# Two of eight chunks of the time convolution's first tap: from ScalarE through PSUM to VectorE's multiply-and-add

## The chip, the cores and the metric

The kernel runs on one core of one Trainium2 chip. The metric is the time of one execution on the device in microseconds (us), as the median of three runs. The profile is one further execution, recorded by the hardware; its times are measured from the start of its span.

## What is computed

Two layers of the same form run over `x` of 4 sequences, 512 time steps and 128 x 64 = 8192 features, all in fp32. Each layer is a linear-attention block, then a convolution over frequency, then the convolution over time that this change touches, then a feed-forward block; each is added to `x`. The part that matters, for one layer:

```python
xn = layernorm(x.reshape(b, t, d), ln_time_g, ln_time_b)
to = lax.conv_general_dilated(swapaxes(xn, 1, 2), time_W, (1,), [(KS - 1, 0)], feature_group_count=d)   # KS = 3, one filter per feature
to = layernorm(swapaxes(to + time_b, 1, 2), time_ln_g, time_ln_b)
x = x + to.reshape(b, t, f, h)
```

With `z` the normalised `x` without its gain and offset, the convolution is, for each feature, `to[t] = a2*z[t] + a1*z[t-1] + a0*z[t-2] + constant`. The three factors are columns of the tile `tap`. In the kernel's words the term with `a1` is the first tap.

## The kernel before

**Tiles.** A tile is 128 consecutive time steps of one sequence, so a layer has 16 tiles and the program 32. The 8192 features lie as 64 chunks of 128 partitions; a chunk of a tile is 128 partitions x 128 time steps. A group is `GC` = 8 chunks (128 x 1024 elements), and a tile has `NG` = 8 groups. The whole tile `x` stays in SBUF as `xt`, the result of the time convolution as `to`. The attention's projections of the next tile are worked on by TensorE (`project_next`, L764) in the waits of the present tile.

**The order.** Each engine has its own hand-written program, and semaphores join them. A tile runs through stages: attention added and the frequency convolution; statistics of `x` (Gram products on TensorE, a few small VectorE instructions, a power on GpSimd, a broadcast by TensorE); the time convolution; statistics of `to` in the same way; normalising `to`, adding it, and the feed-forward block. The two statistics need all 64 chunks, so no stage overlaps the one after its statistics, but for the projections.

**The time-convolution stage**, with groups counted 0 to 7:

- GpSimd subtracts the mean from the groups 1 to 7 (L292), each into one of the three slots of `z`. Group s of 3 and above waits for VectorE to have finished group s-3 (`to_done`).
- VectorE scales a group by the reciprocal deviation (L606), which posts `z_ready`.
- ScalarE takes the group's chunks in turn (L353 to L358): one ACTIVATE writes `a2*z + constant` into `to` (it stands on the helper's line, L314), one writes the first tap `a1*z` shifted by one step into PSUM (`tap_ps`, L354). After the eighth chunk's second instruction it posts `z_used` and saves the last two steps of `z` (L357). It begins group s only when VectorE has finished group s-2.
- VectorE, in one round of its loop (L598 to L620), scales group s and then finishes group g = s-1: it waits for `z_used`, adds the first tap of all eight chunks out of PSUM (L613, one instruction of 128 x 1016), adds what the previous tile left for the first two steps (L614), and adds the last tap chunk by chunk (L617, eight multiply-and-adds `scalar_tensor_tensor` of 128 x 126 with `z` and `to` in SBUF and the factor as one column). The last posts `to_done`.
- TensorE takes the Gram products of a finished group (L681, L682) and then some chunks of the next tile's projection (L696, L697). When group 7 is done, its Gram products, the statistics and the next stage follow.

The loop of VectorE, in short:

```python
dve.wait_ge(centred_done, ...); v.tensor_tensor(z[s], z[s], rstd, ALU.mult)            # L605, L606
dve.wait_ge(z_used, zs(1, g))                                                           # L610
link(v.tensor_tensor(tg[:, :, 1:T], tg[:, :, 1:T], tap_ps[:, g % 2, :, 1:T], ALU.add))  # L613
v.tensor_tensor(tg[:, :, 0:2], tg[:, :, 0:2], head[:, cs, :], ALU.add)                  # L614
for i in range(GC): v.scalar_tensor_tensor(tg[:, i, 2:T], z[..., 0:T - 2], a0, ...)     # L617
```

Of the kernel before, what the change touches and what calls it, by code (L numbers as in the profile page):

```python
# [20 lines left out]
ALU = mybir.AluOpType  # L21
ACT = mybir.ActivationFunctionType
# [7 lines left out]
T = 128  # L30
# [3 lines left out]
GC = 8  # L34
NG = CH // GC
HC = GC // 2
NH = CH // HC
NU = 2 * NH
QC = 16
# [15 lines left out]
def build(nc, x_in, out, weights):  # L55
# [3 lines left out]
    with ExitStack() as ctx:  # L59
        def sb(name, shape, dtype=F32):  # L60
            return ctx.enter_context(nc.sbuf_tensor(name, shape, dtype))
# [13 lines left out]
        z = sb("z", [P, 3, GC, T])  # L75
        mid = sb("mid", [P, 4, 2, HC * T])
        vec = sb("vec", [P, 4, CH])
        tap = sb("tap", [P, 4, CH])
# [26 lines left out]
        fo = mid[:, 0, :, :]  # L105
        vecp = z[:, 0, 0:HC + 1, :].rearrange("p a (b c) -> p (a b) c", c=CH)

# [6 lines left out]
        tap_ps = pf.rearrange("p s a (c t) -> p s (a c) t", t=T)  # L114
# [46 lines left out]
        def tile_loop(eng, body):  # L161

            with eng.Fori(0, BATCH) as b:
                for k in range(TPB):
                    body(k, b * TPB + k, b)
# [3 lines left out]
        def _(sp):  # L169
# [25 lines left out]
            def tile(source, target, layer, n, own, for_xt, after, after2=None):  # L195
# [10 lines left out]
                for q in range(NQ):  # L206
                    sp.wait_ge(x4_done, it * NH + (q + 1) * (QC // HC))
                    sp.dma_start(piece(target, own, q), xt[:, q * QC:(q + 1) * QC, 1:T + 1]).then_inc(stored[q], 16)
# [93 lines left out]
        @block.scalar  # L302
        def _(act):
            def halves(s):

                return [(0, HC, 1), (HC, GC, 2)] if s == 0 else [(0, GC, s + 2)]

            def affine(dst, it, phase, s, scale, bias, also=None, part=None, slot=None):

                for i0, i1, count in halves(s) if part is None else [(*part, s + 2)]:  # L310
                    act.wait_ge(z_ready, (it * 3 + phase) * ZS + count)
                    for i in range(i0, i1):
                        c = GC * s + i
                        last = nc.scalar.activation(dst(i), z[:, s % 2 if slot is None else slot, i, :], ACT.Identity,  # L314
                                                    bias=bias[:, c:c + 1], scale=scale[:, c:c + 1])
                        if also is not None:
                            last = also(i)
                    if part is None or i1 == GC:
                        last.then_inc(z_used, 1)

            with act.Fori(0, LAYERS) as layer:

                act.wait_ge(w_loaded, (layer + 1) * (N_W_LOADS * 16))
                nc.scalar.activation(cols[0:STATE, 5:6], cols[0:STATE, 4:5], ACT.Exp).then_inc(prep_act, 1)
                act.wait_ge(prep_act, layer * 2 + 1)
                nc.scalar.activation(cols[0:STATE, 6:7], cols[0:STATE, 5:6], ACT.Exp, scale=-1.0).then_inc(prep_act, 1)

                def gate(ib):

                    act.wait_ge(gate_in, ib + 1)  # L330
                    nc.scalar.activation(rr, rr, ACT.Tanh, scale=0.5).then_inc(gate_done, 1)

                gate(layer * (TILES + 1))

                def tile(k, n, b):
                    it = layer * TILES + n

                    for s in range(NG + 2):
                        if s < NG:
                            affine(lambda i: to[:, 1 + GC * s + i, 1:T + 1], it, 0, s, vec[:, G2], vec[:, B2])  # L340
                        for j in (2 * s - 3, 2 * s - 2):
                            if 0 <= j < NH:
                                act.wait_ge(conv_done, it * NH + (j + 1))
                                if j >= 2:
                                    act.wait_ge(x2_done, it * NH + (j - 1))
                                nc.scalar.activation(fo[:, j % 2, :], conv_ps[:, j % 2, :], ACT.Gelu_apprx_tanh,  # L346
                                                     bias=cols[:, 0:1]).then_inc(fo_done, 1)

                    for s in range(NG):

                        if s >= 2:
                            act.wait_ge(to_done, it * NG + (s - 1))
                        affine(lambda i: to[:, 1 + GC * s + i, 1:T + 1], it, 1, s, tap[:, 2], tap[:, 3],  # L353
                               lambda i: nc.scalar.activation(tap_ps[:, s % 2, i, 1:T], z[:, s % 3, i, 0:T - 1],  # L354
                                                              ACT.Identity, scale=tap[:, 1, GC * s + i:GC * s + i + 1]),
                               slot=s % 3)
                        nc.scalar.activation(ulast[:, GC * s:GC * (s + 1), :], z[:, s % 3, :, T - 2:T],  # L357
                                             ACT.Identity).then_inc(u_saved, 1)  # L358

                    for s in range(NG + 2):  # L360
                        if s < 2:
                            affine(lambda i: z[:, s % 2, i, :], it, 2, s, vec[:, G4], vec[:, B4])
                        if s >= 2:
                            for u in range(4 * (s - 2), 4 * (s - 1)):
                                act.wait_ge(up_done, it * NU + (u + 1))

                                if u >= 4:
                                    act.wait_ge(down_done, it * NU + (u - 3))
                                nc.scalar.activation(mid[:, u % 4], pf[:, u % 2], ACT.Gelu_apprx_tanh,  # L369
                                                     bias=cols[:, 1 + u % 2:2 + u % 2]).then_inc(mid_done, 1)  # L370
                                if u % 2 == 0 and s < NG:
                                    affine(lambda i: z[:, s % 2, i, :], it, 2, s, vec[:, G4], vec[:, B4],
                                           part=(u // 2 % 2 * HC, (u // 2 % 2 + 1) * HC))
                        if s == 4:
                            gate(layer * (TILES + 1) + n + 1)
                tile_loop(act, tile)


        @block.vector
        def _(dve):  # L380
            v = nc.vector
# [4 lines left out]
            with dve.Fori(0, LAYERS) as layer:  # L386
# [25 lines left out]
                for k in range(3):  # L412
# [3 lines left out]
                                            op0=ALU.mult, op1=ALU.mult))  # L416
                prep(v.scalar_tensor_tensor(out=head0[:, :, 1], in0=vecp[:, W0], scalar=-1.0, in1=vecp[:, B3],
                                            op0=ALU.mult, op1=ALU.mult))
# [113 lines left out]
                def tile(k, n, b):  # L532
# [6 lines left out]
                    link = chain_from(start, batch_steps)  # L539
# [34 lines left out]
                    for s in range(NG + 3):  # L574
# [12 lines left out]
                        for j in (2 * (s - 1) - 3, 2 * (s - 1) - 2):  # L587
                            if 0 <= j < NH:
                                dve.wait_ge(fo_done, it * NH + (j + 1))
# [8 lines left out]
                    for s in range(NG + 1):  # L598
                        g = s - 1
                        if s < NG:  # L600
                            if s == 0:
                                dve.wait_ge(z_used, zs(0, NG - 2))
                                normalise_first(x, 0, ln)
                            else:
                                dve.wait_ge(centred_done, it * (NG - 1) + s)  # L605
                                v.tensor_tensor(z[:, s % 3], z[:, s % 3],  # L606
                                                rows[:, 0:T].unsqueeze(1).to_broadcast([P, GC, T]),
                                                ALU.mult).then_inc(z_ready, 1)
                        if g >= 0:
                            dve.wait_ge(z_used, zs(1, g))  # L610
                            cs = slice(GC * g, GC * (g + 1))
                            tg = to[:, 1 + GC * g:1 + GC * (g + 1), 1:T + 1]
                            link(v.tensor_tensor(tg[:, :, 1:T], tg[:, :, 1:T], tap_ps[:, g % 2, :, 1:T], ALU.add))  # L613
                            v.tensor_tensor(tg[:, :, 0:2], tg[:, :, 0:2], head[:, cs, :], ALU.add).then_inc(head_used, 1)  # L614
                            for i in range(GC):
                                c = GC * g + i
                                last = v.scalar_tensor_tensor(  # L617
                                    out=tg[:, i, 2:T], in0=z[:, g % 3, i, 0:T - 2], scalar=tap[:, 0, c:c + 1],
                                    in1=tg[:, i, 2:T], op0=ALU.mult, op1=ALU.add)
                            last.then_inc(to_done, 1)  # L620
# [31 lines left out]
                    for t in range(NH + 3):  # L652
                        g = t // 2 + 2
# [244 lines left out]
```

## Time and profile before

| | |
|---|---|
| median of 3 runs | 6573.41 us (6569.29 to 6575.0) |
| the profiled execution's own time | 6569.18 us |
| its span | 6567.1 us |
| TensorE's granted clock, mean share of full speed | 0.952 |
| busy share of the span: TensorE, ScalarE, VectorE, GpSimd | 87%, 68%, 66%, 11% |
| DMA, mean | 67 GB/s |

A busy share is a mean over stages that have different limits. A stage's own rows, in order of time, say which engine ends last in it. In the rows of the profile the engines are PE (TensorE), ACT (ScalarE), DVE (VectorE) and POOL (GpSimd); a row names the line, the engine, the operation, the tile written and the tiles read, the shape (partitions x elements) and the count.

### The profile page before, as it was taken

To read this page: it belongs to the slowest core of one execution; us is meant where nothing else is said; L and a number is where in the kernel's file an instruction comes from. 1 tells how busy PE (TensorE), PEld (TensorE's weight loads), DVE (VectorE), ACT (ScalarE), POOL (GpSimd) and SP (SyncE) were. 2 spreads that over 40 slices of the span, in tenths; PEclk is the share of its full clock that TensorE was granted. 3 is DMA by queue.
4 is the path that set the end of the run, shared out by engine and by line. 5 is a ranking of instruction groups with operands and counts; after the bars stand their busy time and mean duration, and the time that the engine had idled before them with its cause. 6 is when DMAs were issued, how large, how long until landed. Compare 5 with 4: busy or idle time off the path is not lost.

```text
span 6567.1 us, 132361 instructions
## 1 busy us (share of the span) xinstructions
PE 5687.3 (87%) x49916; PEld 3182.1 (48%) x49916; DVE 4315.7 (66%) x7639; ACT 4446.9 (68%) x10040; POOL 697.8 (11%) x375
## 2 busy tenths in 40 slices
PE   7888888888898888898888888898888888888988
PEld 5445444545444555444464545444455444454444
DVE  3667666676667676666647676667676666766676
ACT  2776667776767776667727776767766677767676
POOL 0111100111101111101101111101111001111011
PEclk9999999999999999999999999999999999999999
DMA  4221222211222212222232212222212222112221
GB/s 134 78 59 51 60 72 71 78 52 52 66 66 77 69 48 61 63 72 78 85 89 77 70 48 64 60 71 78 61 51 61 69 72 78 52 53 65 69 74 40
DMA packets 306991, 442.40 MB, mean 67 GB/s; under 512 B 8352, under 2 KB 271008, under 8 KB 271264
## 3 DMA queue, kind: packets, MB, share of 16 engines
q1 hardware_dynamic: 306336, 433.62, 22.9%
q8 instruction: 416, 6.82, 0.4%
q14 instruction: 239, 1.96, 0.1%
HBM read 299.38 MB, written 134.22 MB: 66 GB/s over the span
## 4 chain that ended last, share of the span: by engine, by line
issue 80%; ACT 10%; DVE 5%; POOL 3%; PE 1%; POOLq 0%; DVEq 0%; ACTq 0%
ACT to L314 6%; ACT pf L354 4%; POOL z L292 2%; DVE z L606 2%; DVE to L617 1%; POOL stat L278 1%; DVE z L551 1%; DVE to L613 1%; PE py L834 0%; PE pf L824 0%; DVE z L558 0%; PE pg L706 0%; DVE rows L570 0%; ACT rows_b L357 0%; DVE diag L457 0%
## 5 line engine op out<-in xcount | busy, mean ns | idle before, releaser
L369 ACT ACTIVATE mid<-pf,cols 128x1024 f32<-128x1024 f32 x1024 | 1119.0, 1106 | 331.8 <-PE pf L824 314.6
L314 ACT ACTIVATE to<-z,vec 128x128 f32<-128x128 f32 x2048 | 816.9, 482 | 775.7 <-DVE z L558 775.7
L314 ACT ACTIVATE to<-z,tap 128x128 f32<-128x128 f32 x2048 | 987.1, 482 | 258.4 <-DVE z L558 203.2
L824 PE MATMUL pf<-xt,w_up 64*128 64x512 f32 x4096 | 1091.2, 627 | 77.1 <-ACT mid L369 77.1
L314 ACT ACTIVATE z<-z,vec 128x128 f32<-128x128 f32 x2048 | 836.6, 483 | 370.8 <-DVE z L558 366.4
L834 PE MATMUL py<-mid,w_down 128*64 128x512 f32 x4096 | 1001.6, 610 | 0.0
L696 PE MATMUL pa<-xa,w_proj 128*128 128x128 f32 x4352 | 948.0, 301 | 15.6 <-issue 9.8
L697 PE MATMUL pa<-xa,w_proj 128*128 128x128 f32 x4352 | 890.5, 288 | 0.0
L681 PE MATMUL pg<-to 128*64 128x65 f32 x4096 | 366.1, 256 | 507.4 <-DVE to L617 507.0
L785 PE MATMUL pf<-to,w_main 128*128 128x512 f32 x1024 | 588.8, 657 | 216.2 <-ACT mid L346 135.2
L696 PEld LDWEIGHTS pa<-xa,w_proj 128*128 128x128 f32 x4352 | 715.8, 205 | 79.6 <-issue 41.1
L354 ACT ACTIVATE pf<-z,tap 128x127 f32<-128x127 f32 x2048 | 718.0, 351 | 0.0
L697 PEld LDWEIGHTS pa<-xa,w_proj 128*128 128x128 f32 x4352 | 711.4, 205 | 0.0
L292 POOL TENSOR_TENSOR z<-xt,rows 128x1024 f32<-128x1024 f32 x224 | 623.3, 2788 | 616.3 <-DVE to L617 470.7
L824 PEld LDWEIGHTS pf<-xt,w_up 64*128 64x128 f32 x4096 | 347.6, 186 | 700.4 <-ACT mid L369 362.9
L278 POOL TENSOR_TENSOR stat<-stat 128x1 f32<-128x1 f32 x132 | 72.5, 549 | 5232.8 <-DVE stat L453 5232.8
L681 PEld LDWEIGHTS pg<-to 128*64 128x64 f32 x4096 | 327.0, 167 | 541.4 <-DVE to L617 335.5
L581 DVE TENSOR_TENSOR xt<-xt,pf 128x1024 f32<-128x1024 f32 x256 | 312.1, 1219 | 421.4 <-PE pf L750 418.9
L834 PEld LDWEIGHTS py<-mid,w_down 128*64 128x64 f32 x4096 | 250.1, 137 | 670.0 <-issue 518.5
L788 PE MATMUL pf<-to,w_edge 64*64 64x512 f32 x1024 | 559.6, 627 | 0.0
L786 PE MATMUL pf<-to,w_edge 64*64 64x512 f32 x1024 | 559.5, 627 | 0.0
L617 DVE SCALAR_TENSOR_TENSOR to<-z,tap,to 128x126 f32<-128x126 f32 x2048 | 555.7, 345 | 0.0
(120 smaller groups left out, 8339.9 us busy)
## 6 DMA issues: line engine op xcount, KB each, us to landing
xa<-x_dram SPq DMA_DIRECT2D x68, 1024.0 KB, 6.3
xa<-x_mid_dram SPq DMA_DIRECT2D x68, 1024.0 KB, 6.2
xt<-x_dram SPq DMA_DIRECT2D x64, 1024.0 KB, 6.3
x_mid_dram<-xt SPq DMA_DIRECT2D x64, 1024.0 KB, 5.1
xt<-x_mid_dram SPq DMA_DIRECT2D x64, 1024.0 KB, 6.3
out_dram<-xt SPq DMA_DIRECT2D x64, 1024.0 KB, 5.1
w_proj<-w_proj_dram SPq DMA_DIRECT2D x8, 2072.0 KB, 14.6
w_out<-w_out_dram SPq DMA_DIRECT2D x2, 2048.0 KB, 11.6
```

The lines of the kernel that those rows point to most:

```text
L292: nc.gpsimd.tensor_tensor(z[:, s % 3, :, :], xt[:, GC * s:GC * (s + 1), 1:T + 1], mean, ALU.subtract).then_inc(centred_done, 1)
L314: last = nc.scalar.activation(dst(i), z[:, s % 2 if slot is None else slot, i, :], ACT.Identity, bias=bias[:, c:c + 1], scale=scale[:, c:c ...
L354: lambda i: nc.scalar.activation(tap_ps[:, s % 2, i, 1:T], z[:, s % 3, i, 0:T - 1], ACT.Identity, scale=tap[:, 1, GC * s + i:GC * s + i + 1]),
L369: nc.scalar.activation(mid[:, u % 4], pf[:, u % 2], ACT.Gelu_apprx_tanh, bias=cols[:, 1 + u % 2:2 + u % 2]).then_inc(mid_done, 1)
L617: last = v.scalar_tensor_tensor(out=tg[:, i, 2:T], in0=z[:, g % 3, i, 0:T - 2], scalar=tap[:, 0, c:c + 1], in1=tg[:, i, 2:T], op0=ALU.mult ...
L681: mm(bank[0:H, at:at + H + 1], x[:, c, 1:H + 1], x[:, c, 0:H + 1], start=first, stop=last, **more)
L696: mm(pa[:, 0:T], w_proj[:, c, 0:P], xc, start=c == 0, stop=c == CH - 1, skip_group_check=True)
L697: mm(pa[:, T:2 * T], w_proj[:, c, P:2 * P], xc, start=False, stop=c == CH - 1, skip_group_check=True)
L785: mm(conv_ps[:, j % 2, :], w_main[:, :], to[:, c:c + HC, 1:T + 1], start=True, stop=False)
L788: mm(conv_ps[HID:P, j % 2, :], w_edge[0:HID, :], to[0:HID, c + 1:c + HC + 1, 1:T + 1], start=False, stop=True).then_inc(conv_done, 1)
L824: last = mm(pf[:, u % 2, par, :], w_up[own, k * P:(k + 1) * P], xt[own, HC * j:HC * (j + 1), 1:T + 1], start=True, stop=True)
L834: last = mm(py[HID * par:HID * (par + 1), j % 2, :], w_down[:, k, :], mid[:, u % 4, par, :], start=k == 0, stop=k == 1)
```

## The change

A constant `AC` = 6 is added. ScalarE writes the first tap into PSUM for the chunks 0 to 5 of a group alone; `z_used` is posted by the last instruction of the group, which is now the one that writes `to` for chunk 7. VectorE, after its wait for `z_used`, runs two more multiply-and-adds, one each for the chunks 6 and 7, which read `z` and `to` in SBUF; the add out of PSUM that follows takes six chunks (128 x 762 elements). No wait, no DMA and no buffer is added or taken away.

```diff
+AC = GC - 2
...
                         if also is not None:
-                            last = also(i)
+                            last = also(i) or last
...
+                        def first_tap(i):
+                            return nc.scalar.activation(tap_ps[:, s % 2, i, 1:T], z[:, s % 3, i, 0:T - 1],
+                                                        ACT.Identity, scale=tap[:, 1, GC * s + i:GC * s + i + 1])
+
                         affine(lambda i: to[:, 1 + GC * s + i, 1:T + 1], it, 1, s, tap[:, 2], tap[:, 3],
-                               lambda i: nc.scalar.activation(tap_ps[:, s % 2, i, 1:T], z[:, s % 3, i, 0:T - 1],
-                                                              ACT.Identity, scale=tap[:, 1, GC * s + i:GC * s + i + 1]),
-                               slot=s % 3)
+                               lambda i: first_tap(i) if i < AC else None, slot=s % 3)
...
-                            link(v.tensor_tensor(tg[:, :, 1:T], tg[:, :, 1:T], tap_ps[:, g % 2, :, 1:T], ALU.add))
+                            for i in range(AC, GC):
+                                c = GC * g + i
+                                v.scalar_tensor_tensor(out=tg[:, i, 1:T], in0=z[:, g % 3, i, 0:T - 1],
+                                                       scalar=tap[:, 1, c:c + 1], in1=tg[:, i, 1:T],
+                                                       op0=ALU.mult, op1=ALU.add)
+                            link(v.tensor_tensor(tg[:, 0:AC, 1:T], tg[:, 0:AC, 1:T], tap_ps[:, g % 2, 0:AC, 1:T], ALU.add))
```

## Rows read from the trace of the kernel before

**Rows 1.** The page: engines; chain by line; costliest groups (busy us, mean ns).

```profile
PE 5687.3 (87%) x49916; PEld 3182.1 (48%) x49916; DVE 4315.7 (66%) x7639; ACT 4446.9 (68%) x10040; POOL 697.8 (11%) x375
...
ACT to L314 6%; ACT pf L354 4%; POOL z L292 2%; DVE z L606 2%; DVE to L617 1%; POOL stat L278 1%; DVE z L551 1%; DVE to L613 1%; PE py L834 0%; PE pf L824 0%; DVE z L558 0%; PE pg L706 0%; DVE rows L570 0%; ACT rows_b L357 0%; DVE diag L457 0%
...
L314 ACT ACTIVATE to<-z,tap 128x128 f32<-128x128 f32 x2048 | 987.1, 482 | 258.4 <-DVE z L558 203.2
...
L354 ACT ACTIVATE pf<-z,tap 128x127 f32<-128x127 f32 x2048 | 718.0, 351 | 0.0
```

**Rows 2.** Who waited for whom, whole run: us in total, times, longest us.

```profile
PE pg L681 <- DVE to L617: 507.0, 230, 6.3
POOL z L292 <- DVE to L617: 470.7, 160, 4.7
...
DVE to L613 <- ACT pf L354: 235.4, 224, 2.0
...
DVE z L606 <- POOL z L292: 76.4, 32, 2.4
```

**Rows 3.** Timeline of ScalarE, one tile's time-convolution stage: start us, us, what.

```profile
1571.17 0.49 ACT L314 ACTIVATE to<-z,tap 128x128 f32<-128x128 f32 x1 [1.72 <-DVE z L606]
...
1576.70 0.48 ACT L314 ACTIVATE to<-z,tap 128x128 f32<-128x128 f32 x1
...
1582.11 0.20 ACT L357 ACTIVATE rows_b<-z 128x16 f32<-128x16 f32 x1
1582.21 0.48 ACT L314 ACTIVATE to<-z,tap 128x128 f32<-128x128 f32 x1
...
1620.12 3.44 ACT L314 ACTIVATE z<-z,vec 128x128 f32<-128x128 f32 x8 [10.23 <-DVE z L558]
```

**Rows 4.** Timeline of VectorE, the same stage.

```profile
1564.88 0.69 DVE L558 TENSOR_TENSOR z<-z,rows 128x512 f32<-128x512 f32 x1
1567.96 3.18 DVE L606 TENSOR_TENSOR z<-z,rows 128x1024 f32<-128x1024 f32 x1 [2.38 <-POOL z L292]
...
1574.47 1.22 DVE L606 TENSOR_TENSOR z<-z,rows 128x1024 f32<-128x1024 f32 x1
...
1582.20 1.22 DVE L613 TENSOR_TENSOR to<-to,pf 128x1016 f32<-128x1016 f32 x1 [0.87 <-ACT pf L354]
1583.45 0.18 DVE L614 TENSOR_TENSOR to<-to,head 128x16 f32<-128x16 f32 x1
1583.54 2.17 DVE L617 SCALAR_TENSOR_TENSOR to<-z,tap,to 128x126 f32<-128x126 f32 x8
1585.63 1.22 DVE L606 TENSOR_TENSOR z<-z,rows 128x1024 f32<-128x1024 f32 x1
...
1611.12 2.17 DVE L617 SCALAR_TENSOR_TENSOR to<-z,tap,to 128x126 f32<-128x126 f32 x8
...
1614.55 0.23 DVE L439 SCALAR_TENSOR_TENSOR pg<-pg,ident_half 128x64 f32<-128x64 f32 x1 [0.34 <-PE pg L682]
```

**Rows 5.** Timeline of GpSimd, the same stage.

```profile
1565.74 4.31 POOL L292 TENSOR_TENSOR z<-xt,rows 128x1024 f32<-128x1024 f32 x2 [4.55 <-DVE z L558]
1574.70 3.03 POOL L292 TENSOR_TENSOR z<-xt,rows 128x1024 f32<-128x1024 f32 x1 [4.65 <-DVE to L617]
1580.34 3.03 POOL L292 TENSOR_TENSOR z<-xt,rows 128x1024 f32<-128x1024 f32 x1 [2.61 <-DVE to L617]
```

**Rows 6.** Windows: PE, PEld, DVE, ACT, POOL busy us (x), PEclk, DMA share, GB/s.

```profile
1571.00:1577.00 6.00, 2.31 (x34) 2.20 (x34) 4.97 (x13) 5.83 (x18) 2.30 (x1) 0.56 0.00 0
1577.00:1610.00 33.00, 23.86 (x352) 21.84 (x352) 26.43 (x66) 32.90 (x102) 12.87 (x5) 0.87 0.12 34
1610.00:1620.00 10.00, 8.94 (x122) 8.18 (x122) 6.98 (x25) 0.00 (x0) 0.55 (x1) 1.00 0.26 70
```

**Rows 7.** Timeline of TensorE, first and last group's Gram products, and the broadcast.

```profile
1574.85 0.32 PE L681 MATMUL pg<-to 128*64 128x65 f32 x1
...
1613.46 0.22 PE L681 MATMUL pg<-to 128*64 128x65 f32 x1
...
1614.43 0.49 PE L696 MATMUL pa<-xa,w_proj 128*128 128x128 f32 x2
...
1617.94 0.70 PE L706 MATMUL pg<-diag,ones 128*128 128x256 f32 x2
```

## The prediction

> **What bounds the kernel now.** I read the page first, then the chain of waits, the table of waits, and one tile's time-convolution stage in order of time on ScalarE, VectorE and GpSimd. On the page TensorE is busiest, but the chain that ended last runs, where it names work, through L314 and L354, ScalarE's two instructions per chunk of the stage that changes [rows 1]. So the stage has to be read by itself.
>
> In it ScalarE hardly pauses: of 33 us it is busy 32.90 [rows 6], and a group begins every 5.51 us (1576.70 to 1582.21) [rows 3]. Eight pairs L314/L354 take 1582.11 - 1576.70 = 5.41, or 0.676 a pair; the saving of the last steps adds 0.10. VectorE's work for one group, from the start of L613 to the end of the next L606, is 1582.20 to 1586.85 = 4.65 us, and then it waits 0.87 us for ScalarE [rows 4]. That wait comes 224 times, seven a tile, 235.4 us in all [rows 2]. ScalarE therefore sets the pace, and VectorE has 0.87 us to spare.
>
> GpSimd has a place in the same cycle. A subtraction L292 takes 4.31/2 = 2.155 us when nothing is in its way. In the steady groups it shows 3.03 [rows 5]: it starts at 1574.70, behind the start of L606 at 1574.47, and ends 1577.73 - 1575.69 = 2.04 us after L606 ends [rows 4, 5]. The other way round, L606 at 1567.96 finds the second of two subtractions running (until 1570.05) and takes 3.18 instead of 1.22: again its whole work comes after the other's end. So GpSimd's subtraction and a VectorE instruction with two inputs in SBUF do not run side by side; one stands still. L613 reads PSUM and `to`, and it keeps its 1.22 us at 1582.20 while GpSimd still works (1580.34 + 3.03 = 1583.37). L614, with two SBUF inputs, starts at 1583.45, just when GpSimd has ended. Today the subtraction's 2.04 us lie wholly under VectorE's 0.87 us wait and L613.
>
> The stage's end is on the path: TensorE's Gram products wait for L617 [rows 2], VectorE for those at 1614.55 [rows 4], and ScalarE idles 10.23 us until 1620.12 [rows 3]. What the stage gains or loses, the tile gains or loses, 32 times.
>
> **The change part by part.**
>
> *ScalarE.* Two of eight L354 go, 512 in all. An L314 that follows an L314 starts (3.44 - 0.48)/7 = 0.423 us after it [rows 3]. A group's pace becomes 5.51 - 2 x 0.676 + 2 x 0.423 = 5.00 us, and from its start to its last instruction's end 6 x 0.676 + 0.423 + 0.48 = 4.96.
>
> *VectorE.* A multiply-and-add of 126 elements has a single duration of 0.35 and a pitch of (2.17 - 0.35)/7 = 0.26 us [rows 4]; two of 127 cost 0.52. The PSUM add loses 254 elements at (1.22 - 0.69)/512 = 0.00104 us: 0.265. Net +0.255: 4.65 becomes 4.905, and back to back (L606 end 1571.14 to 1575.69, 4.55) 4.805. Were that all, VectorE would still fit into 5.00.
>
> *The port between VectorE and GpSimd.* The new instructions stand right after L606 and have `z` and `to` in SBUF, the same two kinds of input as L606 and L614; L613, which needed no second SBUF input, moves behind them. In five groups a tile (1 to 5) a subtraction is held behind L606 and starts when L606 ends. No row shows a multiply-and-add beside a subtraction. The bounds: nothing, if it runs beside it as L613 does, and 2.04 us a group, if it is held as L606 was. I take 2.04, since L606 is the nearer row, with two SBUF inputs as well.
>
> With it, on this tile: L606 of group 2 ends at 1571.14 + 4.805 = 1575.945. ScalarE ends group 1 only at 1571.17 + 4.96 = 1576.13, so VectorE pauses and GpSimd certainly gets in. From there each of five groups takes 2.04 + 4.905 = 6.945: L606 of group 7 ends at 1575.945 + 34.725 = 1610.67. ScalarE's group 7 ends at 1610.70 + 4.96 = 1615.66; VectorE starts on it at 1615.69 and needs L613's start to L617's end, 1585.71 - 1582.20 = 3.51, plus 0.255. The stage ends at 1619.45, where it ended at 1611.12 + 2.17 = 1613.29. That is +6.16 us a tile and +197 us in 32, on the profiled execution's 6569.2 (span 6567.1 and 2.1 around it): 6766. The runs' median lies 4.2 us above that execution; I forecast 6770.
>
> The Trainium skill ("SBUF — State Buffer", section "Who interferes with whom") says that GpSimd and a VectorE instruction with two SBUF inputs share a port as an exclusive lock: whichever issued first keeps it for its whole instruction, and the second is blocked. The trace agrees with its 3.18 and 3.03. By that rule the subtraction, issued 1 us before the new instruction, goes first, and the sum is the 6766 above; by the row of L613 alone it would be the 6462 below.
>
> *TensorE's clock.* Gaps in TensorE's work cost speed here: 0.56 is granted at the stage's start, where it had idled, 0.87 in the middle, 1.00 at the end [rows 6]; Gram products take 0.32 against 0.22 [rows 7]. Longer groups make longer gaps. Inside the stage TensorE has time for this. Behind it, the path holds the last Gram products and five chunks of projection to the broadcast (1613.46 to 1617.94, 4.5 us); at half speed at most +4.5 us a tile. Groups 6 and 7 will be 5 us apart, as now, so I take nothing, and up to 1.3 us a tile (40 us) for the range.
>
> **The rivals.**
>
> *VectorE keeps the port.* L606 and the new instructions queue with no pause in groups 2 to 5, since ScalarE is then ahead. An instruction starts about 0.08 us before the one in front ends (L606 at 1585.63, L617 until 1585.71), so a held subtraction may not get in until L613, which does not need the port. Then L614 is held: 0.53 for the two, 2.04 for the subtraction, and 1583.45 to 1586.85 = 3.40 for the rest, 5.97 a group. Group 1 still takes 6.945. L606 of group 7 ends at 1575.945 + 6.945 + 4 x 5.97 = 1606.77, the stage at 1606.80 + 4.96 + 3.795 = 1615.56: +2.27 a tile, +73, 6642. For it speaks the overlap; against it that no row shows a queue of VectorE passing a subtraction that already waits.
>
> *No hold: faster.* If a multiply-and-add reads beside GpSimd as L613 does, ScalarE keeps the pace at 5.00. Its group 7 starts at 1571.17 + 6 x 5.00 = 1601.17; the stage ends 4.96 + 3.795 later, 1609.93, -3.36 a tile, -107, 6462. It decides if the new instructions cost under about 0.6 us a group together. The 0.87 us wait speaks for it; L606 at 3.18 against it. The Trainium skill's advice ("ScalarE: Activation LUTs", "Rules for kernel authors") to do multiplications and additions on VectorE rather than ScalarE would lead here.
>
> *The clock at the end.* The forecast plus half speed on the 4.5 us: up to +144, 6910. The 1.00 at 1610 to 1620 speaks against it.
>
> **How the numbers follow.** Forecast 0.57; VectorE keeps the port 0.24; no hold 0.13; clock 0.03; a mix that ends within 0.2% 0.03. About 0.2% (13 us) is what a measurement of this kernel can tell from no change. The forecast's own range is 6735 to 6840 (the 2.04 a tenth off either way is 33, and the clock's 40 above). The range takes in the second case, 6625 to 6840, and leaves out the fast case and the tails. Slower 0.57 + 0.24 + 0.03 = 0.84, same 0.03, faster 0.13.
>
> **What would show it.** In the timeline of VectorE the first new multiply-and-add of the groups 1 to 5 lasts about 2.3 us and ends after the subtraction; L606's period there is 6.9, against 5.5. L292 stays near 3.03. If VectorE keeps the port, the new ones last 0.35, L614 grows to over 1 us and L292 to some 3.5. If there is no hold, VectorE still waits for ScalarE and L606 comes every 5.0 us. ScalarE in the forecast idles about 2 us a group, waiting for L606. The forecast is wrong if both new instructions stay at 0.35 us with a subtraction beside them.

## The result, and the profile after

The changed kernel takes 6737.16 us (median of 4 runs, 6730.53 to 6740.43) against 6571.35 us before (median of 4 runs): a ratio of 1.0253, 95% interval 1.0235 to 1.0271. It is slower by 2.5%. Its profiled execution took 6740.43 us, 171.25 more than that of before.

In the page of the changed kernel the chain by line and the costliest groups (busy us, mean ns | idle before) read:

```profile
DVE to L618 4%; DVE to L625 4%; DVE z L609 3%; POOL z L293 2%; DVE to L621 2%; ACT to L315 2%; POOL stat L279 1%; DVE z L554 1%; ACT pf L355 1%; PE py L842 0%; PE pf L832 0%; DVE z L561 0%; PE pg L714 0%; DVE rows L573 0%; DVE diag L460 0%
...
L315 ACT ACTIVATE to<-z,tap 128x128 f32<-128x128 f32 x2048 | 962.0, 482 | 545.3 <-DVE z L609 342.1
```

L618 is the new multiply-and-add, L621 the PSUM add, L622 the head's add, L625 the last tap, L609 the scaling, L293 GpSimd's subtraction; L315 and L355 are ScalarE's two instructions. The chain that [rows 1] had on ScalarE's L314 and L354 is now on VectorE, with L618 first. ScalarE waits for the scaling, 342.1 us in all, where VectorE had waited for ScalarE [rows 2].

The groups of VectorE by shape, and below the groups 1 to 3 and the last two of one tile in VectorE's timeline (start us, us):

```profile
L625 DVE SCALAR_TENSOR_TENSOR to<-z,tap,to 128x126 f32<-128x126 f32 x2048 | 555.6, 345 | 0.0
L618 DVE SCALAR_TENSOR_TENSOR to<-z,tap,to 128x127 f32<-128x127 f32 x512 | 455.8, 930 | 48.5 <-ACT to L315 48.5
```

```profile
1612.89 1.22 DVE L609 TENSOR_TENSOR z<-z,rows 128x1024 f32<-128x1024 f32 x1
1614.30 2.27 DVE L618 SCALAR_TENSOR_TENSOR to<-z,tap,to 128x127 f32<-128x127 f32 x2 [0.19 <-ACT to L315]
...
1619.63 1.22 DVE L609 TENSOR_TENSOR z<-z,rows 128x1024 f32<-128x1024 f32 x1
1620.77 2.55 DVE L618 SCALAR_TENSOR_TENSOR to<-z,tap,to 128x127 f32<-128x127 f32 x2
1623.23 0.94 DVE L621 TENSOR_TENSOR to<-to,pf 128x762 f32<-128x762 f32 x1
1624.21 0.18 DVE L622 TENSOR_TENSOR to<-to,head 128x16 f32<-128x16 f32 x1
1624.30 2.17 DVE L625 SCALAR_TENSOR_TENSOR to<-z,tap,to 128x126 f32<-128x126 f32 x8
1626.38 1.22 DVE L609 TENSOR_TENSOR z<-z,rows 128x1024 f32<-128x1024 f32 x1
1627.52 2.54 DVE L618 SCALAR_TENSOR_TENSOR to<-z,tap,to 128x127 f32<-128x127 f32 x2
...
1647.74 0.61 DVE L618 SCALAR_TENSOR_TENSOR to<-z,tap,to 128x127 f32<-128x127 f32 x2
...
1652.83 0.61 DVE L618 SCALAR_TENSOR_TENSOR to<-z,tap,to 128x127 f32<-128x127 f32 x2 [1.32 <-ACT to L315]
```

GpSimd's timeline at the same place, then the first instruction of three groups in ScalarE's:

```profile
1619.87 3.03 POOL L293 TENSOR_TENSOR z<-xt,rows 128x1024 f32<-128x1024 f32 x1 [3.71 <-DVE to L625]
1626.62 3.03 POOL L293 TENSOR_TENSOR z<-xt,rows 128x1024 f32<-128x1024 f32 x1 [3.71 <-DVE to L625]
```

```profile
1609.33 0.49 ACT L315 ACTIVATE to<-z,tap 128x128 f32<-128x128 f32 x1 [2.31 <-DVE z L609]
...
1614.27 0.48 ACT L315 ACTIVATE to<-z,tap 128x128 f32<-128x128 f32 x1
...
1620.89 0.49 ACT L315 ACTIVATE to<-z,tap 128x128 f32<-128x128 f32 x1 [1.59 <-DVE z L609]
```

L618 has the shape of L625 but for one element, and its mean is 930 ns against 345. The mean hides two kinds. In the last two groups, where no subtraction runs, the pair takes 0.61, in the very last one behind a wait for ScalarE. Beside a subtraction it takes 2.55: it starts at 1620.77, the subtraction ends at 1619.87 + 3.03 = 1622.90, and the pair ends at 1623.32. A group comes every 6.75 us (1619.63 to 1626.38), against 5.51 before. The subtraction itself still shows the 3.03 of [rows 5], and L609 its 1.22: the loss is on the new instruction alone. The scaling's period, as a mean over 32 tiles, is 6.74 us in five intervals, 4.81 in the first.

From here on the stage is counted from the end of a tile's first scaling to the start of the head's update (L624 before). Summed from the trace's times it is 42.08 us before and 47.22 after: 32 x 5.14 = 164 of the profiled execution's 171. The rest of the tiles, from that update to the end of the next tile's first scaling, took 4955 us before and 4959 after. Summed from the trace's clock records, TensorE ran at the lower of its two levels (1.2 instead of 2.4 GHz) for 637 us before and 865 after; 496 and 719 of these lie in the stage, 122 and 120 in the rest.

### The profile page after: what moved, and what is told of

Same layout as the page of the kernel before. It is cut to its first block, busy times and chain, and to the rows that moved or that the text cites. A ratio compares the mean times of both kernels' runs of the same rounds, so it can differ in the third digit from the quotient of the medians.

```text
span 6738.4 us, 132361 instructions
## 1 busy us (share of the span) xinstructions
PE 5770.6 (86%) x49916; PEld 3256.2 (48%) x49916; DVE 4667.6 (69%) x8151; ACT 4315.0 (64%) x9528; POOL 697.4 (10%) x375
## 4 chain that ended last, share of the span: by engine, by line
issue 79%; DVE 14%; POOL 3%; ACT 2%; PE 2%; POOLq 0%; DVEq 0%; ACTq 0%
DVE to L618 4%; DVE to L625 4%; DVE z L609 3%; POOL z L293 2%; DVE to L621 2%; ACT to L315 2%; POOL stat L279 1%; DVE z L554 1%; ACT pf L355 1%; PE py L842 0%; PE pf L832 0%; DVE z L561 0%; PE pg L714 0%; DVE rows L573 0%; DVE diag L460 0%
## 5 line engine op out<-in xcount | busy, mean ns | idle before, releaser
L315 ACT ACTIVATE to<-z,tap 128x128 f32<-128x128 f32 x2048 | 962.0, 482 | 545.3 <-DVE z L609 342.1
L315 ACT ACTIVATE to<-z,vec 128x128 f32<-128x128 f32 x2048 | 816.9, 482 | 764.1 <-DVE z L561 764.1
L315 ACT ACTIVATE z<-z,vec 128x128 f32<-128x128 f32 x2048 | 836.3, 482 | 381.4 <-DVE z L561 377.0
L704 PE MATMUL pa<-xa,w_proj 128*128 128x128 f32 x4352 | 987.2, 312 | 17.7 <-issue 11.9
L705 PE MATMUL pa<-xa,w_proj 128*128 128x128 f32 x4352 | 924.8, 297 | 0.5 <-issue 0.5
L704 PEld LDWEIGHTS pa<-xa,w_proj 128*128 128x128 f32 x4352 | 750.0, 215 | 83.4 <-issue 43.0
L705 PEld LDWEIGHTS pa<-xa,w_proj 128*128 128x128 f32 x4352 | 746.2, 215 | 0.0
L293 POOL TENSOR_TENSOR z<-xt,rows 128x1024 f32<-128x1024 f32 x224 | 622.9, 2787 | 777.7 <-DVE to L625 632.1
L625 DVE SCALAR_TENSOR_TENSOR to<-z,tap,to 128x126 f32<-128x126 f32 x2048 | 555.6, 345 | 0.0
L645 DVE SCALAR_TENSOR_TENSOR xt<-py,cols,xt 128x512 f32<-128x512 f32 x512 | 382.6, 747 | 225.7 <-PE py L842 223.2
```

The source lines that it names most:

```text
L293: nc.gpsimd.tensor_tensor(z[:, s % 3, :, :], xt[:, GC * s:GC * (s + 1), 1:T + 1], mean, ALU.subtract).then_inc(centred_done, 1)
L625: last = v.scalar_tensor_tensor(out=tg[:, i, 2:T], in0=z[:, g % 3, i, 0:T - 2], scalar=tap[:, 0, c:c + 1], in1=tg[:, i, 2:T], op0=ALU.mult ...
L704: mm(pa[:, 0:T], w_proj[:, c, 0:P], xc, start=c == 0, stop=c == CH - 1, skip_group_check=True)
L705: mm(pa[:, T:2 * T], w_proj[:, c, P:2 * P], xc, start=False, stop=c == CH - 1, skip_group_check=True)
```

## The experiments

The theory: a subtraction that waits gets the port at the end of VectorE's scaling, and the next VectorE instruction with two inputs in SBUF stands still until it is over. The first rival: the new instruction is slow of itself (it reads what ScalarE has just written, behind a wait). All experiments start from the changed kernel, and their edits are shown shortened. Each ratio is to the kernel before as it ran beside them: 6568.79 us beside the first four, 6562.87 on another chip beside the last three.

**The PSUM add first.**

```diff
+ v.tensor_tensor(tg[:, 0:AC, 1:T], tg[:, 0:AC, 1:T], tap_ps[:, g % 2, 0:AC, 1:T], ALU.add)
  for i in range(AC, GC): last = v.scalar_tensor_tensor(...)
- link(v.tensor_tensor(tg[:, 0:AC, 1:T], ...))
+ link(last)
```

> The changed kernel with its PSUM add put ahead of the two new multiply-and-adds. Theory (GpSimd's waiting subtraction takes the port when L606 ends, and the next VectorE instruction with two SBUF inputs stands still until it is over): the PSUM add, 0.97 us, now runs under the subtraction, so of the 1.93 us hold 0.96 is left; a group every 5.78 us instead of 6.74, stage 42.5 us instead of 47.3, 6582 us. Rival (the first multiply-and-add is slow of itself, for the wait on ScalarE or the data just written): nothing changes, 6737 us.

Measured: 6570.24 us, ratio to before 0.9999 (0.9989 to 1.0008). VectorE's timeline, with the add on L616 and the new pair on L619, and then GpSimd's:

```profile
1585.75 1.22 DVE L609 TENSOR_TENSOR z<-z,rows 128x1024 f32<-128x1024 f32 x1
1586.89 0.94 DVE L616 TENSOR_TENSOR to<-to,pf 128x762 f32<-128x762 f32 x1
1587.74 1.68 DVE L619 SCALAR_TENSOR_TENSOR to<-z,tap,to 128x127 f32<-128x127 f32 x2
1589.46 0.18 DVE L623 TENSOR_TENSOR to<-to,head 128x16 f32<-128x16 f32 x1
```

```profile
1585.98 3.04 POOL L293 TENSOR_TENSOR z<-xt,rows 128x1024 f32<-128x1024 f32 x1 [2.85 <-DVE to L626]
```

The add runs at its full speed under the subtraction (which ends at 1589.02 here), and the pair falls from 2.55 to 1.68. A group comes every 5.89 us (5.78 expected), the stage is 42.94 us. The same instructions in another order take back 4.28 of the 5.14 us that the stage had lost; the rival falls. What is left of the hold, about 1.07 us a group, still costs more than ScalarE's shorter work brings: the stage is 0.86 us longer than before, 28 us in 32 tiles. That the total nonetheless equals that of the kernel before is chance, since the rest of the tiles took 4920 us here and 4955 there.

**The addend in PSUM.**

```diff
- affine(lambda i: to[:, 1 + GC * s + i, 1:T + 1], ...
+ affine(lambda i: to[:, 1 + GC * s + i, 1:T + 1] if i < AC else tap_ps[:, s % 2, i, :], ...
+ v.tensor_copy(tg[:, AC:GC, 0:1], tap_ps[:, g % 2, AC:GC, 0:1])
  v.scalar_tensor_tensor(out=tg[:, i, 1:T], in0=z[:, g % 3, i, 0:T - 1], scalar=tap[:, 1, c:c + 1],
-                        in1=tg[:, i, 1:T], op0=ALU.mult, op1=ALU.add)
+                        in1=tap_ps[:, g % 2, i, 1:T], op0=ALU.mult, op1=ALU.add)
```

> ScalarE writes its a2*z + constant of chunks 6 and 7 into the two free PSUM slots; the new multiply-and-adds read their addend there (one SBUF input instead of two), and one small copy brings the first time step into SBUF. Theory: they run beside the subtraction; the hold moves on to L622, the next instruction with two SBUF inputs, which is ready 1.55 us behind L606 and finds the subtraction for another 0.4; a group every 5.3 us, 6508 us. Rival (no hold is left, ScalarE sets the pace at 5.0): 6465 us. Rival (slow of themselves): 6737 us.

Here L610 is the scaling, L620 the new pair, L623 the PSUM add, L624 the expectation's L622. Measured: 6498.99 us, ratio 0.9889 (0.9872 to 0.9905), 1.1% less than the kernel before. VectorE's and then GpSimd's timeline:

```profile
1566.36 1.22 DVE L610 TENSOR_TENSOR z<-z,rows 128x1024 f32<-128x1024 f32 x1
1567.49 0.15 DVE L617 COPY to<-pf 128x2 f32<-128x2 f32 x1
1567.56 0.60 DVE L620 SCALAR_TENSOR_TENSOR to<-z,tap,pf 128x127 f32<-128x127 f32 x2
1568.08 0.94 DVE L623 TENSOR_TENSOR to<-to,pf 128x762 f32<-128x762 f32 x1
1569.05 0.61 DVE L624 TENSOR_TENSOR to<-to,head 128x16 f32<-128x16 f32 x1
```

```profile
1566.59 3.04 POOL L293 TENSOR_TENSOR z<-xt,rows 128x1024 f32<-128x1024 f32 x1 [2.27 <-DVE to L627]
```

Every instruction with at most one SBUF input runs freely beside the subtraction, the new pair too (0.60). The first with two SBUF inputs, the head's add of 16 elements, takes 0.61 instead of 0.18: it starts at 1569.05 and ends at 1569.66, and the subtraction ends at 1569.63. The hold moved there, and the period is 5.30 us, as expected. The Trainium skill ("SBUF — State Buffer", section "Who interferes with whom") says that a VectorE instruction with at most one SBUF input, outside the two-port modes, does not contend with GpSimd, and that one with two contends with a GpSimd instruction that reads SBUF; these rows agree with both halves.

**One chunk instead of two** (`AC = GC - 1`).

> One chunk instead of two on VectorE (AC = 7). Theory: a single instruction behind L606 pays the whole hold of 1.93 us; only its own 0.13 us a group is saved, a group every 6.62 us, 6720 us. Rival (the loss grows with the work moved): half of it, 6654 us.

Measured: 6741.6 us, ratio 1.0259 (1.0242 to 1.0276). VectorE's timeline:

```profile
1622.33 1.22 DVE L609 TENSOR_TENSOR z<-z,rows 128x1024 f32<-128x1024 f32 x1
1623.47 2.28 DVE L618 SCALAR_TENSOR_TENSOR to<-z,tap,to 128x127 f32<-128x127 f32 x1
1625.67 1.07 DVE L621 TENSOR_TENSOR to<-to,pf 128x889 f32<-128x889 f32 x1
```

A single instruction pays the whole hold (2.28), and the period is 6.61 us (6.62 expected). Half the work moved costs as much as all of it, so the loss does not grow with the work. The total was expected at 6720 and came out no lower than the change's. The stage did fall, 47.22 to 46.59 us (20 us in 32 tiles), but the rest of the tiles took 4993 us instead of 4959. That rest differs between these profiled executions although no line of it was touched (4920 us with the PSUM add first), and it follows TensorE's clock. Within the rest the lower level was granted for 122 us in the kernel before, 120 in the change, 38 with the PSUM add first and 182 here; with half of these times taken off, as what half speed costs, the rests are 4894, 4899, 4902 and 4902 us. In the kernel before, a tile's rest at a granted clock of 1.00 took 155.0 us, one at 0.96 took 161.2. Why the clock falls in one tile and not in another is not shown. The stage's own numbers are therefore compared; totals carry the differences of the rest, up to 73 us (4920 to 4993).

**The subtraction in halves.**

```diff
- nc.gpsimd.tensor_tensor(z[:, s % 3, :, :], xt[:, GC * s:GC * (s + 1), 1:T + 1], mean, ALU.subtract).then_inc(centred_done, 1)
+ for i0 in (0, HC):
+     last = nc.gpsimd.tensor_tensor(z[:, s % 3, i0:i0 + HC, :],
+                                    xt[:, GC * s + i0:GC * s + i0 + HC, 1:T + 1], mean, ALU.subtract)
+ last.then_inc(centred_done, 1)
```

> The changed kernel with GpSimd's subtraction cut into two instructions of half a group (1.08 us each). Theory that whoever waits at the end of an instruction goes next, taken strictly: the halves and the two multiply-and-adds alternate, the hold stays near 1.9 us, 6740 us or some 10 more. Rival (VectorE's queued second multiply-and-add goes before the second half): the second half runs under the PSUM add, the hold is about 0.95, a group every 5.8 us, 6580 us.

Measured: 6724.35 us, ratio 1.0242 (1.0225 to 1.0259). L611 scales, and L620 is the new instruction. The timelines of VectorE and then of GpSimd, in windows that hold one instruction of each pair:

```profile
1616.28 1.22 DVE L611 TENSOR_TENSOR z<-z,rows 128x1024 f32<-128x1024 f32 x1
1617.42 1.29 DVE L620 SCALAR_TENSOR_TENSOR to<-z,tap,to 128x127 f32<-128x127 f32 x1
...
1618.63 1.27 DVE L620 SCALAR_TENSOR_TENSOR to<-z,tap,to 128x127 f32<-128x127 f32 x1
...
1619.82 0.94 DVE L623 TENSOR_TENSOR to<-to,pf 128x762 f32<-128x762 f32 x1
```

```profile
1616.52 2.04 POOL L294 TENSOR_TENSOR z<-xt,rows 128x512 f32<-128x512 f32 x1 [3.45 <-DVE to L627]
...
1618.51 1.23 POOL L294 TENSOR_TENSOR z<-xt,rows 128x512 f32<-128x512 f32 x1
```

The scaling ends at 1617.50 and the first half at 1618.56; the first multiply-and-add ends at 1618.71, 1.21 after the scaling; the second half ends at 1619.74; the second multiply-and-add ends at 1619.90. The two engines alternate, instruction by instruction: VectorE has the second multiply-and-add ready right behind the first, and the second half still goes before it. The second half also starts earlier by the trace, at 1618.51 against 1618.63, so these rows do not tell taking turns from an order of start. The period is 6.67 us against 6.74, so cutting the subtraction gains next to nothing in this order; the stage is 47.79 us, since the tile's first interval now has a hold too (5.74 us). The lower total comes from the rest, 4924 us: the first scaling, at whose end the count begins, ends some 0.85 us earlier in a tile.

**The roles of ScalarE's two results exchanged.** The addend in PSUM still left the last tap and the head's add with two SBUF inputs. Here `a2*z + constant` goes to PSUM and the first tap to SBUF; all that VectorE does between two scalings then has at most one SBUF input.

```diff
- activation(tap_ps[:, s % 2, i, 1:T], z[:, s % 3, i, 0:T - 1], ...)            # first tap
+ activation(to[:, 1 + GC * s + i, 2:T + 1], z[:, s % 3, i, 0:T - 1], ...)
- affine(lambda i: to[:, 1 + GC * s + i, 1:T + 1], ...
+ affine(lambda i: tap_ps[:, s % 2, i, :], ...
...
+ aff = tap_ps[:, g % 2]
+ v.tensor_tensor(aff[:, :, 0:2], aff[:, :, 0:2], head[:, cs, :], ALU.add)
+ for i in range(GC): last = v.scalar_tensor_tensor(out=aff[:, i, 2:T], in0=z[..., 0:T - 2], scalar=a0, in1=aff[:, i, 2:T], ...)
+ link(last)
+ for i in range(AC, GC): v.scalar_tensor_tensor(out=tg[:, i, 1:T], in0=z[..., 0:T - 1], scalar=a1, in1=aff[:, i, 1:T], ...)
+ v.tensor_tensor(tg[:, 0:AC, 1:T], tg[:, 0:AC, 1:T], aff[:, 0:AC, 1:T], ALU.add)
+ last = v.tensor_copy(tg[:, :, 0:1], aff[:, :, 0:1])
```

With no chunk moved to VectorE (`AC` = 8):

> ScalarE's two results change places: a2*z + constant of all eight chunks goes into PSUM, the first tap into SBUF. VectorE adds the two first steps and the last tap in PSUM, then the first tap from SBUF (all of one SBUF input), and copies the first time step. Only L609 is left with two SBUF inputs. ScalarE still does all eight first taps. Theory (ScalarE's 5.51 us a group is the bound where the port is free): a group every 5.5 us, 6570 to 6580 us, as before the change. Rival (the port was the true bound before, ScalarE's wait only its shadow): VectorE's own 4.85 us, 6510 us.

With one (`AC` = 7):

> The same with the first tap of one chunk on VectorE by a multiply-and-add with its addend in PSUM. Theory: ScalarE's pace, 5.26 us a group, 6520 us. Rival (work on VectorE still pays a hold of 1.9): 6700 us and above.

With two, as in the change (`AC` = 6):

> The same with two chunks on VectorE, as in the change. Theory: ScalarE 5.00 and VectorE 1.14 + 0.10 + 2.15 + 0.52 + 0.97 + 0.15 = 5.03 meet; a group every 5.05 us, no instruction beside L609 grows under a subtraction, 6470 us. Rival (instructions that read and write PSUM are slower by some 0.05 each on VectorE): a group every 5.5 us, 6570 us. Rival (a hold is left): 6740 us.

| first taps left on ScalarE | us | ratio to before (95%) | period of a group, us | stage, us |
|---|---|---|---|---|
| 8 | 6556.92 | 0.9991 (0.9981 to 1.0000) | 5.53 | 42.23 |
| 7 | 6509.11 | 0.9921 (0.9905 to 0.9938) | 5.23 | 40.21 |
| 6 | 6464.43 | 0.9850 (0.9834 to 0.9866) | 4.96 | 38.44 |

With a free port and eight taps the period is that of before, 5.53, and VectorE still waits for ScalarE: ScalarE was the bound, and the port's hold lay under it. The total is below the 6570 to 6580 us expected, but beside a kernel before of 6562.87.

```profile
1579.22 0.18 DVE L617 TENSOR_TENSOR pf<-pf,head 128x16 f32<-128x16 f32 x1 [0.84 <-ACT to L355]
```

Each tap taken from ScalarE now gives 0.27 to 0.30 us a group. With six, VectorE's timeline, then the subtraction beside it on GpSimd, then ScalarE's first instruction of two groups:

```profile
1566.65 1.21 DVE L609 TENSOR_TENSOR z<-z,rows 128x1024 f32<-128x1024 f32 x1
1567.90 0.18 DVE L617 TENSOR_TENSOR pf<-pf,head 128x16 f32<-128x16 f32 x1
1567.99 2.14 DVE L620 SCALAR_TENSOR_TENSOR pf<-z,tap,pf 128x126 f32<-128x126 f32 x8
1570.16 0.60 DVE L626 SCALAR_TENSOR_TENSOR to<-z,tap,pf 128x127 f32<-128x127 f32 x2
1570.68 0.94 DVE L629 TENSOR_TENSOR to<-to,pf 128x762 f32<-128x762 f32 x1
1571.54 0.17 DVE L630 COPY to<-pf 128x8 f32<-128x8 f32 x1
```

```profile
1566.88 3.02 POOL L293 TENSOR_TENSOR z<-xt,rows 128x1024 f32<-128x1024 f32 x1 [1.92 <-DVE to L630]
```

```profile
1562.95 0.46 ACT L315 ACTIVATE pf<-z,tap 128x128 f32<-128x128 f32 x1
...
1567.90 0.46 ACT L315 ACTIVATE pf<-z,tap 128x128 f32<-128x128 f32 x1
```

The subtraction runs to 1569.90 beside L617 and L620, and neither grows (0.18 and 2.14, against 0.18 and 2.17 in [rows 4]). ScalarE begins a group every 4.95 us. In these groups neither it nor VectorE waits for the other any longer, so the two paces meet. This is the change's purpose with the port out of the way, 1.5% faster than before.

## Why the prediction was right in direction and 33 us high

*What bounds the kernel.* ScalarE's pace was the bound, as read: the eight-tap kernel with a free port keeps 5.53 us.

*ScalarE.* The work taken off it was sized right: 5.00 us a group forecast, 4.96 in the last kernel. In the change ScalarE took 4.94 us for group 1 (1609.33 to 1614.27), but that could not show in the time: from then on it waits 1.6 to 1.7 us a group for the scaling (some 2 forecast).

*VectorE's own work.* The 4.805 us back to back was measured as 4.81 in the first interval.

*The port.* The step that decided the sign held: the new instruction, with two SBUF inputs, stood still behind a subtraction that was waiting, in groups 1 to 5 alone. The term of the sum was mis-sized: 6.945 us a group against 6.74, five times a tile, 1.0 us, and with it 6.16 instead of 5.14 for the stage, 33 us in 32 tiles. Two parts made it. The subtraction does end 2.04 us after the scaling, but the hold is 6.74 - 4.81 = 1.93 us: the PSUM add starts 0.33 us after the subtraction's end (1622.90 to 1623.23), where behind an unhindered pair it starts 0.44 us after the scaling's end, so 0.11 of the pair's own time lies under the subtraction. And the 4.905 counted from an idle start, where the back-to-back 4.81 applied. The measured time lies 2 us inside the forecast's own 6735 to 6840. That the total was off by 33 too is chance: the rest of the execution added 7 us that were not forecast, and the median came out 3.3 us below the profiled execution and not 4.2 above it.

*VectorE keeps the port.* In groups 2 to 5 ScalarE was ahead, and the new instruction started before the scaling had ended (1620.77 against 1619.63 + 1.22 = 1620.85). It still waited until the subtraction was over. The overlap of two VectorE instructions does not keep the port, here or with the halves.

*No hold.* This rival's premise failed, and its price had a fault of its own. I gave 6462 us for new instructions that run freely. The addend in PSUM is just that case, and it took 6499: the hold goes to the head's add, and the period is 5.30 and not 5.00. Of the 0.52 us a group that the rival hoped to win (5.52 to 5.00), 0.22 came. A time near the 6462 was reached only when the two results had changed places as well (6464, a ratio of 0.985), so that nothing behind the scaling could be held.

*The clock.* The granted clock fell from 0.952 to 0.936, but the added time at the lower level lies in the stage, where VectorE set the pace. The rest of the tiles stayed at 4959 against 4955 us, so taking nothing for it was right here, though partly by luck: with nearly the same stage the one-chunk kernel had 182 us at the lower level there instead of 120, and its rest was 34 us longer, most of the 40 that the range allowed.

## What to carry to other kernels

An engine's idle time is not free room if another engine uses it, as GpSimd used VectorE's wait here: look at what runs beside the wait and through which operands, and count what a moved instruction reads and not only how long it takes. Where VectorE and GpSimd work beside each other, give VectorE's instructions one of their inputs in PSUM, or put those that have one there first in line. When one hold is removed, name the next instruction with the same needs, and work out the period with the hold on that one.

## What the runs showed of the hardware

Two things that no row of the kernel before had shown. With instructions waiting on both sides, the port went back and forth between VectorE and GpSimd at the end of each instruction: two multiply-and-adds that take 0.26 us each when free took 1.21 and 1.19, with a half subtraction before each. Whether they take turns or go by the order of start stays open. And a multiply-and-add that reads and writes PSUM is no slower than one in SBUF: eight in 2.14 us against 2.17.
